# Context matmuls of a target-attention kernel packed by four values of t of one history image instead of two values of two images, with scores and loads in image order

## The chip, the core and the metric

One core of a Trainium2 chip. Times are device microseconds of one launch; the time of the kernel before is the median of three runs, and one more look comes from one profiled execution. Lower is better.

## The reference

For each of 2048 targets there is a history of 200 items of 128 features. Queries come from the target, keys and values from the history, with 4 heads of 32; a mask of 0 and 1 hides items.

```python
q = (target_item @ W_q).reshape(b, H, HD)
k = (history_sequence @ W_k).reshape(b, S, H, HD)
v = (history_sequence @ W_v).reshape(b, S, H, HD)
scores = jnp.einsum('bhd,bshd->bhs', q, k) / SCALE
scores = jnp.where(mask[:, None, :] == 0, NEG, scores)
attn = jax.nn.softmax(scores, axis=-1)
out = jnp.einsum('bhs,bshd->bhd', attn, v).reshape(b, A)
return out @ W_o
```

All is float32; the history alone is 210 MB.

## The kernel before

The weights are merged ahead of the loop: w_qk (W_q by W_k of a head) turns a target into a vector u per head that is multiplied with the raw history, and w_vo (W_v by W_o) is applied to the attention-weighted mean of the raw history. So the history is never projected.

An **image** is a tile hist of 128 partitions by 25 by 128: 16 targets, of which each has 8 partitions (j) with 25 values of t. A **pair** p is two images, i = 0 and 1, that is 32 targets; there are 64 pairs. The images lie in 6 slots, so three pairs are in flight (RING = 3), and a **round** is three pairs with common query and output matmuls. A step of TensorE handles pair q; "ring 0, 1, 2" is q modulo 3. The loop on TensorE runs ring 2, 0, 1; the steps around it are unrolled, and the other engines' programs are unrolled in full. The order on each engine is written out by hand, and semaphores join the engines.

- SyncE loads each image in two parts by t (HALVES, 12 and 13 values, L158), once the slot is free (ctx_done), and the masks (L149) and targets (L171).
- VectorE turns each part of an image in 32x32 blocks (turn, L468) so that features lie on the partitions; three tiles blocks take them. In turn come maximum (L477: mask added, minimum of negated scores), and turn_probs (L486, L488, L492: reciprocal, weights, transpose).
- TensorE, in step(q): place (L277) spreads the probabilities; turn_context (L304) transposes the context of pair q - 1 and sums its partial shares; then, by ring, transpose_target (L247), combine (L252, u of a round) or outputs (L311, result of a round); scores (L263) of pair q + 1, one call per image; context (L294) of pair q. A float32 matmul leaves two records in the trace, for the weight load (PEld) and the matmul each.
- ScalarE: exponent (L392), finish (L410, context out of PSUM), expand (L401, p_pad from the placed probabilities, eight instructions), copy_context (L416), and a copy of the round (L382, L387 or L424).
- GpSimd writes u into its padded tile u_pad (L206) and turns the mask into an addend (L210).

context uses TensorE as eight tiles of 64 rows by 32 columns: alpha picks the half of the rows (and the PSUM tile), and four column groups work side by side. In the kernel before, these are 2 images by 2 values of t (par); each column group collects its own sum, and turn_context adds the two shares of an image by its moving operand par_sel. The 68 idle transposes (L358) run on TensorE ahead of the first scores.

## Time and profile before

| | us |
|---|---|
| median of three runs | 601.32 (596.54 to 606.25) |
| profiled execution | 596.54 |
| its span | 594.7 |
| TensorE busy | 551.6 (93%) |
| VectorE busy | 520.8 (88%) |
| ScalarE busy | 265.9 (45%) |
| GpSimd busy | 306.3 (52%) |

The span is what the profiler recorded from the first to the last instruction; the execution's own time lies 1.8 us above. Busy time is the union of an engine's instructions, so matmuls that overlap count once. The granted clock of TensorE is at full speed in all but a few slices at the start and the last ones.

### The profile page before, as it was taken

The page shows a single profiled execution, that of the slowest core. Times are in us where ns is not written, and L with a number is a line of the kernel's source. Part 1 is how long each engine was busy: PE and PEld are TensorE (multiplying, and loading weights), DVE is VectorE, ACT ScalarE, POOL GpSimd, SP SyncE. Part 2 cuts the span into 40 slices and gives each one's busy share as a digit, 9 for nine tenths or more (in the row PEclk, how much of TensorE's full clock was granted, in tenths as well). Part 3 has the DMA queues.
Part 4 walks back from the last instruction along what each step waited for, and adds up shares of the span by engine and source line. Part 5 has one row for each costly group of instructions (what it writes and reads, how often), then busy time and mean ns, then how long its engine had stood idle before and what let it go on. Part 6 is the DMA issues. An engine that isn't in the chain of part 4 may idle for free.

```text
span 594.7 us, 41652 instructions
## 1 busy us (share of the span) xinstructions
PE 551.6 (93%) x18637; PEld 444.7 (75%) x18637; DVE 520.8 (88%) x577; ACT 265.9 (45%) x909; POOL 306.3 (52%) x1123
## 2 busy tenths in 40 slices
PE   5789789999999999999999999999999999999985
PEld 4666567787777878787787877878787777877865
DVE  4576778999999999999999999999999999999960
ACT  2033334554455445544554455445544554455532
POOL 6535353644637465383744737456383654737300
PEclk9978999999999999999999999999999999999998
DMA  8957879999999999999999999999999999999930
GB/s 314 398 178 249 282 279 406 399 400 403 404 408 399 406 406 404 401 402 404 402 406 402 406 401 402 407 400 409 403 403 402 410 398 402 401 406 401 398 134 7
DMA packets 49807, 219.17 MB, mean 369 GB/s; under 512 B 5888, under 2 KB 16656, under 8 KB 49760
## 3 DMA queue, kind: packets, MB, share of 16 engines
q1 hardware_dynamic: 49056, 217.60, 92.9%
q0 software_dynamic: 704, 1.05, 0.5%
q8 instruction: 16, 0.26, 0.2%
q14 instruction: 31, 0.25, 0.1%
HBM read 217.58 MB, written 1.05 MB: 368 GB/s over the span
## 4 chain that ended last, share of the span: by engine, by line
PE 81%; ACT 8%; issue 5%; DVE 4%; DMA 1%; SPq 1%; POOLq 0%; POOL 0%; DVEq 0%
PE ps_c L294 30%; PE ps_s L263 28%; PE ps_p L277 11%; ACT p_pad L401 8%; PE ps_y L304 4%; PE ps_u L252 3%; PE ps_u L311 3%; DVE blocks L468 3%; PE ps_p L358 2%; DMA w_in<-L_rec_W_o 1%; DVE probs_t L492 1%; DVE weights L488 1%; SPq L149 0%; SPq L158 0%; SPq L143 0%
## 5 line engine op out<-in xcount | busy, mean ns | idle before, releaser
L468 DVE STREAM_TRANSPOSE blocks<-hist 128x1536 f32<-128x1536 f32 (+1 forms) x256 | 455.7, 1814 | 9.0 <-DMA hist<-r_history_sequence 8.7
L206 POOL COPY u_pad<-u_sb 32x32 f32<-32x32 f32 x1024 | 234.2, 229 | 196.2 <-ACT u_sb L387 138.2
L263 PE MATMUL ps_s<-blocks,u_pad 128*32 128x200 f32 x4096 | 198.9, 342 | 14.8 <-ACT p_pad L401 9.7
L294 PE MATMUL ps_c<-hist,p_pad 64*32 64x128 f32 x12800 | 202.2, 272 | 8.7 <-issue 6.5
L294 PEld LDWEIGHTS ps_c<-hist,p_pad 64*32 64x32 f32 x12800 | 183.5, 106 | 30.5 <-issue 28.2
L401 ACT ACTIVATE p_pad<-ps_p,own 128x200 f32<-128x200 f32 x512 | 170.2, 444 | 42.9 <-PE ps_p L277 42.9
L263 PEld LDWEIGHTS ps_s<-blocks,u_pad 128*32 128x32 f32 x4096 | 125.7, 111 | 71.8 <-DVE blocks L468 25.6
L410 ACT COPY ctx_sb<-ps_c 128x128 f32<-128x128 f32 x128 | 27.8, 269 | 139.7 <-PE ps_c L294 139.7
L210 POOL TENSOR_SCALAR bias<-mask 128x200 f32<-128x200 int32 x64 | 56.4, 882 | 61.2 <-DVE neg_max L477 56.7
L392 ACT ACTIVATE probs<-neg_score,neg_max 128x200 f32<-128x200 f32 x64 | 29.6, 463 | 125.9 <-DVE neg_max L477 125.9
L277 PE MATMUL ps_p<-probs_t,place_sel 128*64 128x112 f32 x1024 | 64.0, 267 | 7.9 <-DVE probs_t L492 5.4
L277 PEld LDWEIGHTS ps_p<-probs_t,place_sel 128*64 128x64 f32 x1024 | 50.2, 138 | 24.6 <-DVE probs_t L492 16.5
L477 DVE CUSTOM_DVE_ANT_0 neg_score<-ps_s,bias 128x200 f32<-128x200 f32 x64 | 23.5, 367 | 37.2 <-PE ps_s L263 37.0
L304 PE MATMUL ps_y<-par_sel,ctx_sb 128*128 128x64 f32 x256 | 42.6, 289 | 0.0
L304 PEld LDWEIGHTS ps_y<-par_sel,ctx_sb 128*128 128x128 f32 x256 | 33.8, 192 | 9.2 <-issue 0.3
L492 DVE STREAM_TRANSPOSE probs_t<-weights 128x224 f32<-128x224 f32 x64 | 26.3, 411 | 2.8 <-DVE weights L488 0.2
L416 ACT COPY ctx_t<-ps_y 128x128 f32<-128x128 f32 x64 | 28.0, 437 | 0.1
L252 PE MATMUL ps_u<-x_t,w_qk 128*128 128x96 f32 x176 | 24.8, 286 | 0.9 <-ACT w_qk L430 0.9
L311 PE MATMUL ps_u<-w_vo,ctx_t 128*96 128x128 f32 x176 | 23.5, 277 | 0.5 <-ACT ctx_t L416 0.5
L488 DVE TENSOR_SCALAR weights<-probs,inv_sum 128x200 f32<-128x200 f32 x64 | 21.5, 336 | 2.3
L252 PEld LDWEIGHTS ps_u<-x_t,w_qk 128*128 128x128 f32 x176 | 22.2, 198 | 1.3 <-ACT w_qk L430 1.1
L311 PEld LDWEIGHTS ps_u<-w_vo,ctx_t 128*96 128x96 f32 x176 | 19.9, 163 | 0.8 <-ACT ctx_t L416 0.6
(42 smaller groups left out, 110.4 us busy)
## 6 DMA issues: line engine op xcount, KB each, us to landing
hist<-r_history_sequence SPq DMA_DIRECT2D x128, 832.0 KB, 8.1
hist<-r_history_sequence SPq DMA_DIRECT2D x128, 768.0 KB, 5.8
mask<-r_mask SPq DMA_DIRECT2D x64, 100.0 KB, 6.0
x_sb<-r_target_item SPq DMA_DIRECT2D x21, 48.0 KB, 8.5
out<-out_sb POOLq DMA_DIRECT2D x21, 48.0 KB, 4.7
w_in<-L_rec_W_q SPq DMA_DIRECT2D x1, 64.0 KB, 1.9
w_in<-L_rec_W_k SPq DMA_DIRECT2D x1, 64.0 KB, 2.0
w_in<-L_rec_W_v SPq DMA_DIRECT2D x1, 64.0 KB, 4.5
```

Source lines behind the costliest of these rows:

```text
L206: pool.tensor_copy(to, source[Q * c:Q * c + Q, a]).then_inc(u_pad_ready, 1)
L210: pool.tensor_scalar(bias[p % 2][:, :], mask_sb[p % RING][:, :], 0.0, BIG, ALU.is_equal, ALU.mult).then_inc(bias_ready, 1)
L252: mm = pe.matmul(ps_u[:, h * ROUND:(h + 1) * ROUND], w_qk[:, h, :], x_t[:, :], start=True, stop=True)
L263: mm = pe.matmul(ps_s[ring][Q * b:Q * b + Q, 0:S].rearrange("p (t j) -> p t j", j=J), u_pad[ring][:, i, b, c, :], blocks[slot][:, :, c, J ...
L277: mm = pe.matmul(ps_p[64 * alpha:64 * alpha + 64, 0:4 * TQ * 16].rearrange("p (q x i r) -> p x q i r", q=TQ, x=4, i=2)[:, x], place_sel[:, ...
L294: mm = pe.matmul(ps_c[alpha][at:at + Q, 0:D], p_pad[ring][rows, t + par, i, :], hist[2 * ring + i][rows, t + par, :], start=(t == 0), stop ...
L304: mm = pe.matmul(ps_y[:, 64 * alpha:64 * alpha + 64], ctx_sb[:, alpha, :], par_sel[:, :, :].rearrange("p i r -> p (i r)"), start=True, sto ...
L311: mm = pe.matmul(ps_u[0:ROUND, H * ROUND:H * ROUND + D], ctx_t[:, h, :], w_vo[:, h, :], start=(h == 0), stop=(h == H - 1))
L392: act.activation(probs[p % 2][:, :], neg_score[p % 2][:, :], ACT.Exp, bias=neg_max[:, 0:1], scale=-1.0, accum_out=row_sum[p % 2][:, 0:1]). ...
L401: op = act.activation(p_pad[p % RING][:, :, :, H * k:H * k + H].rearrange("p t i h -> p (t i) h"), source[:, k // 4], ACT.Copy, scale=own[ ...
L468: dve.transpose(blocks[g % BLOCKS][:, t0:t1].rearrange("p t c k -> p (t c k)"), hist[g % SLOTS][:, t0:t1, :].rearrange("p t d -> p (t d)") ...
L492: dve.transpose(probs_t[:, :, :].rearrange("p q r -> p (q r)"), weights[:, :]).then_inc(probs_turned, 1)
```

## The change

Four things are rewritten together.

1. context(ring, i) now handles one image: the four column groups are four values of t, and the images' sums lie beside each other in PSUM (columns i x 128). finish copies 256 elements a partition instead of 128.
2. turn_context has a matmul for each alpha and image, four instead of two, with the selection share_sel of 32 columns that adds four shares. share_sel is made by VectorE, par_sel by GpSimd is gone.
3. The order: in step, scores of image 0 come right behind place, and turn_context comes behind both scores calls and the wait for p_pad (expanded). VectorE turns both parts of image 0, then both of image 1; SyncE loads in that order, and waits for the context of a whole image where it waited for half of both. scores of an image waits for its own two turns alone.
4. 63 idle transposes instead of 68.

```diff
-                for h, (t0, t1) in enumerate(HALVES):
-                    for i in range(2):
-                        g = 2 * p + i
-                        wait(sp, ctx_done, 2 * (p - RING) + h + 1)
+                for i in range(2):
+                    g = 2 * p + i
+                    for h, (t0, t1) in enumerate(HALVES):
+                        wait(sp, ctx_done, g - SLOTS + 1)
...
             def scores(p, ring, i):
-                pe.wait_ge(turned, 4 * p + i + 3)
+                pe.wait_ge(turned, 4 * p + 2 * i + 2)
...
-            def context(ring, half):
-                t0, t1 = HALVES[half]
-                for t in range(t0, t1, 2):
+            def context(ring, i):
+                for t in range(0, T, 4):
                     for alpha in range(2):
                         rows = slice(64 * alpha, 64 * alpha + 64)
-                        for i in range(2):
-                            for par in range(min(2, t1 - t)):
-                                at = Q * (2 * i + par)
-                                mm = pe.matmul(
-                                    ps_c[alpha][at:at + Q, 0:D],
-                                    p_pad[ring][rows, t + par, i, :],
-                                    hist[2 * ring + i][rows, t + par, :],
-                                    start=(t == 0), stop=(t + par + 2 >= T),
-                                )
+                        for x in range(min(4, T - t)):
+                            mm = pe.matmul(
+                                ps_c[alpha][Q * x:Q * x + Q, i * D:(i + 1) * D],
+                                p_pad[ring][rows, t + x, i, :],
+                                hist[2 * ring + i][rows, t + x, :],
+                                start=(t == 0), stop=(t + x + 4 >= T),
+                            )
                 mm.then_inc(ctx_done, 1)

             def turn_context():
                 for alpha in range(2):
-                    mm = pe.matmul(ps_y[:, 64 * alpha:64 * alpha + 64], ctx_sb[:, alpha, :],
-                                   par_sel[:, :, :].rearrange("p i r -> p (i r)"), start=True, stop=True)
+                    for i in range(2):
+                        at = 64 * alpha + Q * i
+                        mm = pe.matmul(ps_y[:, at:at + Q], ctx_sb[:, alpha, i, :], share_sel[:, :],
+                                       start=True, stop=True)
                 mm.then_inc(ctx_t_done, 1)
...
                 place(q)
-                if not first:
-                    pe.wait_ge(ctx_copied, 2 * q)
-                    turn_context()
+                if ahead:
+                    scores(q + 1, (ring + 1) % RING, 0)
...
                 if ahead:
-                    scores(q + 1, (ring + 1) % RING, 0)
-                    pe.wait_ge(expanded, q + 1)
                     scores(q + 1, (ring + 1) % RING, 1)
-                else:
-                    pe.wait_ge(expanded, q + 1)
+                pe.wait_ge(expanded, q + 1)
+                if not first:
+                    pe.wait_ge(ctx_copied, 2 * q)
+                    turn_context()
                 context(ring, 0)
                 context(ring, 1)
...
                 if p < NP:
-                    turn(p, 1, 0)
+                    turn(p, 0, 1)
                 if p >= 1:
                     turn_probs(p - 1)
                 if p < NP:
-                    turn(p, 0, 1)
+                    turn(p, 1, 0)
                     turn(p, 1, 1)
```

TensorE's program in the ring 0 step of the loop, before (matmuls by tiles, weights' columns and streamed columns, and count; the REGISTER_ALU and ISA rows are waits' bookkeeping):

```order
L277 MATMUL ps_p<-probs_t,place_sel 64x7x16 x8
L319 REGISTER_ALU
L304 MATMUL ps_y<-par_sel,ctx_sb 128x64 x2
L252 MATMUL ps_u<-x_t,w_qk 128x96 x4
L257 ISA
L259 ISA
L263 MATMUL ps_s<-blocks,u_pad 32x200 x16
L257 REGISTER_ALU
L263 MATMUL ps_s<-blocks,u_pad 32x200 x16
L294 MATMUL ps_c<-hist,p_pad 32x128 x100
```

And the same step in the changed kernel:

```order
L275 MATMUL ps_p<-probs_t,place_sel 64x7x16 x8
L255 ISA
L257 ISA
L261 MATMUL ps_s<-blocks,u_pad 32x200 x16
L250 MATMUL ps_u<-x_t,w_qk 128x96 x4
L255 REGISTER_ALU
L261 MATMUL ps_s<-blocks,u_pad 32x200 x16
L328 REGISTER_ALU
L302 MATMUL ps_y<-share_sel,ctx_sb 128x32 x4
L290 MATMUL ps_c<-hist,p_pad 32x128 x100
```

The first scores moved up behind place, combine between the halves, and turn_context, now four matmuls, right ahead of context.

VectorE's program in before, from one maximum to the next (blocks and hist with their numbers; an image with an odd number is image 1 of its pair, 1536 elements are the first part and 1664 the second):

```order
L477 ISA neg_score1,neg_max<-ps_s0,bias1 128x200
L477 ISA neg_max 128x1
L468 STREAM_TRANSPOSE blocks0<-hist3 128x1536
L486 RECIPROCAL inv_sum<-row_sum1 128x1
L488 TENSOR_SCALAR weights<-probs1,inv_sum 128x200
L492 STREAM_TRANSPOSE probs_t<-weights 128x224
L468 STREAM_TRANSPOSE blocks2<-hist2 128x1664
L468 STREAM_TRANSPOSE blocks0<-hist3 128x1664
L468 STREAM_TRANSPOSE blocks1<-hist4 128x1536
L477 ISA neg_score0,neg_max<-ps_s1,bias0 128x200
```

And in the changed kernel:

```order
L476 ISA neg_score1,neg_max<-ps_s0,bias1 128x200
L476 ISA neg_max 128x1
L467 STREAM_TRANSPOSE blocks2<-hist2 128x1664
L485 RECIPROCAL inv_sum<-row_sum1 128x1
L487 TENSOR_SCALAR weights<-probs1,inv_sum 128x200
L491 STREAM_TRANSPOSE probs_t<-weights 128x224
L467 STREAM_TRANSPOSE blocks0<-hist3 128x1536
L467 STREAM_TRANSPOSE blocks0<-hist3 128x1664
L467 STREAM_TRANSPOSE blocks1<-hist4 128x1536
L476 ISA neg_score0,neg_max<-ps_s1,bias0 128x200
```

The second part of image 0 (hist2) moved ahead of the three probability instructions, the first part of image 1 (hist3) behind them.

## Rows read from the trace of the kernel before

**Rows 1.** The page: span, busy time of each engine, GB/s in 40 slices.

```profile
span 594.7 us, 41652 instructions
...
PE 551.6 (93%) x18637; PEld 444.7 (75%) x18637; DVE 520.8 (88%) x577; ACT 265.9 (45%) x909; POOL 306.3 (52%) x1123
...
GB/s 314 398 178 249 282 279 406 399 400 403 404 408 399 406 406 404 401 402 404 402 406 402 406 401 402 407 400 409 403 403 402 410 398 402 401 406 401 398 134 7
```

**Rows 2.** The page: the chain that ended last, by engine.

```profile
PE 81%; ACT 8%; issue 5%; DVE 4%; DMA 1%; SPq 1%; POOLq 0%; POOL 0%; DVEq 0%
```

**Rows 3.** Timeline of TensorE, one trip: start, length (us), line, tiles, count.

```profile
332.79 0.99 PE L277 MATMUL ps_p<-probs_t,place_sel 128*64 128x112 f32 x16
333.71 0.66 PE L304 MATMUL ps_y<-par_sel,ctx_sb 128*128 128x64 f32 x4
334.21 1.07 PE L311 MATMUL ps_u<-w_vo,ctx_t 128*96 128x128 f32 x8
335.20 2.98 PE L263 MATMUL ps_s<-blocks,u_pad 128*32 128x200 f32 x64
338.11 3.10 PE L294 MATMUL ps_c<-hist,p_pad 64*32 64x128 f32 x200
341.37 0.99 PE L277 MATMUL ps_p<-probs_t,place_sel 128*64 128x112 f32 x16
...
342.78 0.25 PE L247 MATMUL ps_u<-ident,x_sb 96*128 96x96 f32 x1
343.16 1.56 PE L263 MATMUL ps_s<-blocks,u_pad 128*32 128x200 f32 x32
345.19 1.56 PE L263 MATMUL ps_s<-blocks,u_pad 128*32 128x200 f32 x32 [0.47 <-ACT p_pad L401]
346.68 3.10 PE L294 MATMUL ps_c<-hist,p_pad 64*32 64x128 f32 x200
349.78 0.99 PE L277 MATMUL ps_p<-probs_t,place_sel 128*64 128x112 f32 x16
...
358.21 0.99 PE L277 MATMUL ps_p<-probs_t,place_sel 128*64 128x112 f32 x16
```

**Rows 4.** Timeline of VectorE and ScalarE, another trip, ring 1 step.

```profile
306.44 0.12 DVE L486 RECIPROCAL inv_sum<-row_sum 128x1 f32<-128x1 f32 x1
...
307.30 5.32 DVE L468 STREAM_TRANSPOSE blocks<-hist 128x1664 f32<-128x1664 f32 x3
...
307.46 0.43 ACT L410 COPY ctx_sb<-ps_c 128x128 f32<-128x128 f32 x2 [2.04 <-PE ps_c L294]
...
308.47 2.66 ACT L401 ACTIVATE p_pad<-ps_p,own 128x200 f32<-128x200 f32 x8 [0.57 <-PE ps_p L277]
...
312.88 0.37 DVE L477 CUSTOM_DVE_ANT_0 neg_score<-ps_s,bias 128x200 f32<-128x200 f32 x1 [0.26 <-PE ps_s L263]
...
313.29 0.46 ACT L392 ACTIVATE probs<-neg_score,neg_max 128x200 f32<-128x200 f32 x1 [1.80 <-DVE neg_max L477]
...
314.87 0.12 DVE L486 RECIPROCAL inv_sum<-row_sum 128x1 f32<-128x1 f32 x1
```

**Rows 5.** Weight loads: the page's group of L304, and the timeline of combine's eight.

```profile
L304 PEld LDWEIGHTS ps_y<-par_sel,ctx_sb 128*128 128x128 f32 x256 | 33.8, 192 | 9.2 <-issue 0.3
...
325.73 0.97 PEld L252 LDWEIGHTS ps_u<-x_t,w_qk 128*128 128x128 f32 x8
```

**Rows 6.** The page's groups: context matmuls; busy us, mean ns of one.

```profile
L294 PE MATMUL ps_c<-hist,p_pad 64*32 64x128 f32 x12800 | 202.2, 272 | 8.7 <-issue 6.5
```

**Rows 7.** First history transfer of a pair: issue and landing.

```profile
DMA to landing us min/median/max: 4.6/4.6/4.6
```

**Rows 8.** Waits of SyncE's queue: us in total, times, longest.

```profile
SPq L158 <- PE ps_c L294: 358.3, 66, 9.9
```

**Rows 9.** Timeline of the tail, TensorE, last context.

```profile
583.24 4.64 PE L294 MATMUL ps_c<-hist,p_pad 64*32 64x128 f32 x200 [2.17 <-ACT p_pad L401]
```

**Rows 10.** Groups by line: the idle transposes ahead of the first scores.

```profile
L358 PE MATMUL ps_p<-ident 128*128 128x128 f32 x68 | 9.6, 314 | 0.8 <-ACT w_vo L436 0.8
```

More of the change, by code:

```diff
@@ L35, in target_attention @@
     LOOPS = (NP - 1) // RING - 1
-    IDLE_TURNS = 68
+    IDLE_TURNS = 63
     assert D == P and GROUP * J == P and S == T * J and NP == RING * (LOOPS + 1) + 1
@@ L67, in target_attention @@
         weights = sb("weights", [P, TQ * Q])
-        ctx_sb = sb("ctx_sb", [P, 2, D])
+        ctx_sb = sb("ctx_sb", [P, 2, 2, D])
         ctx_t = sb("ctx_t", [P, H, ROUND])
@@ L80, in target_attention @@
         place_sel = sb("place_sel", [P, 4, 2, B4, J])
-        par_sel = sb("par_sel", [P, 2, Q])
+        share_sel = sb("share_sel", [P, Q])
         ps_s = [ps(f"ps_s{n}", [P, 512]) for n in range(RING)]
@@ L160, in _ @@
                         ).then_inc(hist_loaded[g % SLOTS][h], 16)
-                    if i == 1 and h == 0 and p == 0:
+                    if i == 0 and p == 0:
                         load_mask(0)
-                    if i == 1 and h == 0 and p + 1 < NP:
+                    if i == 0 and p + 1 < NP:
                         load_mask(p + 1)
-                    if p == 0 and h == 0 and i == 1:
+                    if p == 0 and i == 0:
                         for n, w in ((2, w_v), (3, w_o)):
@@ L187, in _ @@
                                  ).then_inc(sel_ready, 1)
-            shares = ident[:, :].rearrange("p (i e r) -> p e i r", i=2, e=2)
-            pool.tensor_tensor(par_sel[:, :, :], shares[:, 0], shares[:, 1], ALU.add).then_inc(sel_ready, 1)
             pool.wait_ge(u_pad_zero, RING)
@@ L211, in mask_bias @@
                                    ALU.is_equal, ALU.mult).then_inc(bias_ready, 1)
-            pool.wait_ge(sel_ready, 3)
+            pool.wait_ge(sel_ready, 2)
             spread(0)
@@ L346, in _ @@
             combine(0)
-            pe.wait_ge(sel_ready, 3)
+            pe.wait_ge(sel_ready, 2)
             pe.wait_ge(vo_loaded, 32)
@@ L396, in expand @@
                 act.wait_ge(placed, p + 1)
-                act.wait_ge(own_ready, 1)
+                act.wait_ge(own_ready, 2)
                 wait(act, ctx_done, 2 * (p - RING) + 2)
@@ L409, in finish @@
                 for alpha in range(2):
-                    act.copy(ctx_sb[:, alpha, :], ps_c[alpha][:, 0:D]).then_inc(ctx_copied, 1)
+                    act.copy(ctx_sb[:, alpha, :, :], ps_c[alpha][:, 0:2 * D].rearrange("p (i d) -> p i d", i=2)).then_inc(ctx_copied, 1)
             def copy_context(p):
@@ L461, in _ @@
                               AX.XY, ALU.add).then_inc(own_ready, 1)
+            dve.tensor_reduce(share_sel[:, :], ident[:, :].rearrange("p (x r) -> p r x", x=4),
+                              AX.X, ALU.add).then_inc(own_ready, 1)
             def turn(p, i, half):
```

## The prediction

> **What bounds the kernel now.** I read the page's busy table first, then the chain of waits, then the steady part of the timeline engine by engine. The span is 594.7 us and the profiled execution took 596.54 us, so 1.8 us lie around the span. The busy table says TensorE 93%, VectorE 88%, and the row of GB/s stands at about 402 from the 7th slice on [rows 1]. Three resources close to their limit need a second view: the chain that ended last runs 81% through TensorE and only 4% through VectorE [rows 2]. The timeline of TensorE shows why [rows 3]. One trip of the loop is three steps: ring 1 from 332.79 to 341.37 (8.58 us), ring 2 to 349.78 (8.41), ring 0 to 358.21 (8.43), together 25.42 us, 8.47 a step. In rings 0 and 1 one group follows the other with no wait. The one real hole is in ring 2: the first half of scores starts at 343.16, the second only at 345.19, although a half needs 1.49 us (345.19 to 346.68); that is 0.54 us, put down to p_pad.
>
> VectorE is nearly as full: from one reciprocal (306.44) to the next (314.87) are 8.43 us, and it idles 0.26 of them, waiting for scores [rows 4]. Its own need is 8.17 us a step. The history is the third limit: a pair is 2 x 128 x 25 x 128 x 4 bytes of history, 3.28 MB, and 0.13 MB of mask, targets and output, 8.4 us at 405 GB/s [rows 1]. So TensorE (8.47 less the hole) leads, and nothing below 8.4 us a step is to be had whatever the change does.
>
> **Weight loads of turn_context.** It goes from 2 matmuls to 4, each with a 128x128 weight load. A float32 matmul leaves two records, so 4 load records become 8. What does one more cost? The order of the timeline tells: four records of L304 take 0.50 us from start to the next group's start (333.71 to 334.21) with 64 columns streamed; eight of L311 take 0.99 (334.21 to 335.20) with 128 [rows 3]. Twice the columns, the same 0.12 us a record: the count of records decides, not the columns. The eight loads of L252 take 0.97 us, one 128x128 load 0.192, so they start (0.97 - 0.19) / 7 = 0.111 us apart [rows 5]. Four more are **+0.44 us a step**. The halved column count (64 to 32) gives nothing back by these rows. Bounds: 0, if the streamed columns decided after all, and 4 x 0.19 = 0.77 if loads did not overlap; I take 0.44, since three groups with different column counts agree on it.
>
> The Trainium skill, "TensorE: Matmul & The Clock Gate", section "LDWEIGHTS", puts a load of P columns at P / 1.2 ns, 107 ns for 128; the trace's 111 ns agrees. The same page, section "Back-to-back issue gap", gives for an isolated matmul N / 2.4 + 2.5 ns, by streamed columns alone; by that rule the change would be nearly free in this group, and that is the second rival below.
>
> **Context.** The same 100 matmuls, but in another pattern. In before, eight tiles (two row groups by four column groups) work in turn: 25 values of t make twelve full rounds of eight and one half round. 200 records take 3.10 us, (3.10 - 0.27) / 199 = 0.0142 us each, 0.23 a round of sixteen records [rows 6]. After, each image makes six full rounds and one of two matmuls (t = 24, one column group). The next image starts on the very tile that still works on t = 24 of the image before, so it waits for the rest of that round: 6 matmuls, 12 records, x 0.0142 = **+0.17 us a step**. Bounds 0 (a tile takes a new matmul at once) to 0.23 (a whole round).
>
> **Scores split and moved.** Scores of image 0 now follow place at once, the combine, outputs or transposes group comes between the halves, and the second half no longer waits for p_pad. Both halves together take 2.91 us (335.20 to 338.11), a half alone 1.49 [rows 3]: the seam costs 2 x 1.49 - 2.91 = **+0.07** in rings 0 and 1; bounds 0 and 0.2. In ring 2 they were apart already. There the hole of **0.54** goes: place starts at 341.37 and p_pad is there at 345.19, 3.82 us later, and the new order has place 0.92, half 1.49, transposes some 0.22, half 1.49, 4.12 us of work to cover it. Cover is short by 0.3 us only; if it went, up to 0.5 us a trip returned. The transposes' slot, 0.38 us for a single matmul of 0.25 (342.78 to 343.16), loses the wait for VectorE's third turn: **-0.15**.
>
> **Who is late next.** Count from the end of the second scores half (A). VectorE: maximum at A + 0.13, 0.30; the new turn(p, 0, 1) about 1.8; ready for the reciprocal at A + 2.2. ScalarE: copy_context now waits for the moved turn_context, A + 0.94, then its copy, one of the three round copies, then exponent 0.46 [rows 4], and the engine's queue holds exponent behind all of them: A + 2.2 to 2.7. The three probability instructions take 0.86 (306.44 to 307.30 [rows 4]), so place's input is there at A + 3.2 to 3.7. TensorE arrives there at A + 0.94 + 3.27 = 4.2. Covered by at least 0.5 us; then VectorE's last two turns end at A + 6.6 to 7.2, TensorE wants them at 6.9 in ring 2 and 7.6 in the others: at most 0.3 us a trip, which I leave in the range. The wider ScalarE copies (256 instead of 128 elements; two now take 0.43) lie in the 0.57 us that it idles before p_pad [rows 4]: nothing.
>
> **SyncE and the slots.** The queue now waits for a whole image's context instead of half of both; either way half of the bytes are freed at mid-context and half at its end. But context starts 0.94 us later after A. A first transfer of a pair lands 4.6 us after issue [rows 7]; freed at A + 2.7, it lands at A + 7.3, and VectorE wants it 1.7 us before the next A. That asks for a step of 9.0 where a ring 2 step would take 8.3; the 0.5 us of slack above takes it up. The wait of the queue for context, 358.3 us in all [rows 8], shows that it stands ready for each release.
>
> **The sum.** Ring 0: 8.43 + 0.44 + 0.17 + 0.07 = 9.11. Ring 1: 8.58 + 0.68 = 9.26. Ring 2: 8.41 + 0.44 + 0.17 - 0.54 - 0.15 = 8.33. Together 26.70 against 25.42: +0.43 a step, 62 steps, +26.5 us. The first and last contexts add 0.3. At the tail, the last step waits 2.17 us for p_pad [rows 9], and turn_context used to lie under that wait; now it comes behind it, 0.50 + 0.44 exposed, and the final turn and its copies add 0.6: +1.6. Five idle transposes fewer at 9.6 / 68 = 0.141 us [rows 10]: -0.7. One reduction on VectorE and one GpSimd instruction less at the start are hidden by the wait for the first history. In all +27.7 us: 596.5 becomes 624.2 against its own execution. The median of the runs before is 601.3, and the three spread over 10 us, so I put the median after at **627 us** (+4 to 5%). About 2% is what a measurement of this kernel can tell from no change.
>
> **Rivals.**
> First, **the order turns against itself**: exponent is queued behind copy_context and the history is freed later, so VectorE becomes the engine that is waited for. It decides once the transfer takes 0.5 us longer than the 4.6, or exponent's input loses the 0.5 us of slack; steps then become about 9.1 to 9.3, +0.65 to 0.85 x 62 = 40 to 53 us, 637 to 652. For it: the queue runs at its limit today, and the transfer just behind the first has nothing in front of it that shrinks. Against: at 9 us a step the queue has 0.6 us of slack it never had. Chance 0.12.
>
> Second, **the added turns are free** (streamed columns decide, as the isolated-gap rule has it): 27.7 - 0.44 x 64 = about 0, so 596 to 603, no change. Against it stand the equal paces of L304 and L311. Chance 0.08.
>
> Third, **faster**: all three TensorE terms vanish and the waits go, 25.42 - 0.69 = 24.73, 8.24 a step; but the history holds it at 8.4, so at most 0.07 x 62 = 4 us there. More could come only from the start, where the slices of 15 us carry only 178 to 282 GB/s between the second and the seventh [rows 1], four slices at about 60% of the later rate: if scores of image 0 ahead of image 1's history removed half of that loss, 12 us would go, 585. Against: each of those steps still waits for both images' scores, exponent and place in the same order. Chance 0.04.
>
> **Numbers.** The forecast has 0.76 and by the bounds of its terms reaches from 610 to 640. The range must leave out 2 in 10 at most: 607 to 644. Slower by over 2%: 0.88; within 2%: 0.08; faster: 0.04.
>
> **What the profile after would show.** Eight L302 load records in about 0.95 us; context 3.25 to 3.35 us instead of 3.10, with a gap near its middle; no p_pad wait in the ring 2 scores; VectorE idle before maximum about 0.7 us a step instead of 0.26; DMA near 380 GB/s instead of 402. I am wrong if the L302 group stays near 0.5 us, or if VectorE shows waits for history or for exponent in the steady part.

## The result and the profile after

The changed kernel takes 626.89 us (median of four runs, 626.34 to 628.51) against 602.93 for the kernel before on the same chip (596.54 to 606.25, four runs): ratio 1.0458, 95% interval 1.0411 to 1.0506. It is slower, and 627 was forecast. The profiled execution took 630.3 us, its span 628.5.

The page of the changed kernel, as in [rows 1] and [rows 2] (span, busy time, GB/s in 40 slices, the instruction queue, the chain by engine):

```profile
span 628.5 us, 42154 instructions
...
PE 595.6 (95%) x18888; PEld 486.1 (77%) x18888; DVE 528.6 (84%) x578; ACT 280.7 (45%) x909; POOL 306.1 (49%) x1122
...
GB/s 317 359 217 275 327 255 366 369 350 376 367 381 379 388 379 372 400 363 387 379 395 376 363 383 392 380 378 373 397 370 379 385 392 377 366 381 388 379 78 7
...
q8 instruction: 17, 0.28, 0.2%
...
PE 88%; DMA 5%; issue 3%; DVE 2%; SPq 1%; ACT 1%; POOLq 0%; POOL 0%; DVEq 0%
```

TensorE is still the longest piece of the chain, 88% now against 81%, and the DMA rate stands at about 380 GB/s instead of 402. The history no longer sets a floor; TensorE has more to do in a step. Its timeline, one trip of the loop, answers to [rows 3]:

```profile
332.06 0.99 PE L275 MATMUL ps_p<-probs_t,place_sel 128*64 128x112 f32 x16
...
334.47 0.30 PE L245 MATMUL ps_u<-ident,x_sb 96*128 96x96 f32 x1
334.70 1.56 PE L261 MATMUL ps_s<-blocks,u_pad 128*32 128x200 f32 x32
336.19 1.08 PE L302 MATMUL ps_y<-share_sel,ctx_sb 128*128 128x32 f32 x8
337.20 3.29 PE L290 MATMUL ps_c<-hist,p_pad 64*32 64x128 f32 x200
340.42 0.99 PE L275 MATMUL ps_p<-probs_t,place_sel 128*64 128x112 f32 x16
...
343.89 1.56 PE L261 MATMUL ps_s<-blocks,u_pad 128*32 128x200 f32 x32
345.38 1.08 PE L302 MATMUL ps_y<-share_sel,ctx_sb 128*128 128x32 f32 x8
346.39 3.29 PE L290 MATMUL ps_c<-hist,p_pad 64*32 64x128 f32 x200
349.61 0.99 PE L275 MATMUL ps_p<-probs_t,place_sel 128*64 128x112 f32 x16
...
358.96 0.99 PE L275 MATMUL ps_p<-probs_t,place_sel 128*64 128x112 f32 x16
```

Ring 2 runs from 332.06 to 340.42 (8.36 us), ring 0 to 349.61 (9.19), ring 1 to 358.96 (9.35), together 26.90 us against 25.42. In ring 2 the second half of scores follows the transposes at once (334.70), where before it waited for p_pad; the hole is gone. turn_context, eight records now, occupies 336.19 to 337.20, 1.01 us instead of 0.50. context starts at 337.20 and place at 340.42, 3.22 us instead of 3.10.

One trip is a sample. Over 51 steps (starts of place in step 8 and step 59: 112.71 and 544.55 before, 114.30 and 574.16 after) a step takes 8.47 us before and **9.02 after**. The spans differ by 33.8 us (628.5 - 594.7): 1.6 up to step 8, 28.0 in the 51 steps, 4.2 behind them. All "mean steps" below are read in this way.

VectorE and ScalarE, from the ring 0 and 1 steps, as in [rows 4]:

```profile
347.70 0.16 DVE L485 RECIPROCAL inv_sum<-row_sum 128x1 f32<-128x1 f32 x1
...
349.71 0.65 ACT L407 COPY ctx_sb<-ps_c 128x256 f32<-128x256 f32 x2 [2.04 <-PE ps_c L290]
...
352.55 1.78 DVE L467 STREAM_TRANSPOSE blocks<-hist 128x1536 f32<-128x1536 f32 x1 [0.40 <-DMA hist<-r_history_sequence]
...
354.69 0.37 DVE L476 CUSTOM_DVE_ANT_0 neg_score<-ps_s,bias 128x200 f32<-128x200 f32 x1 [0.36 <-PE ps_s L261]
```

VectorE's reciprocal comes 2.3 us after the start of turn_context (345.38), place 1.9 us later still, so the exponent queued behind copy_context is not waited for. But before its third turn of the group VectorE now idles 0.40 us for a history transfer, and ahead of maximum 0.36. The two ScalarE copies of the context take 0.65 us instead of 0.43 and end ahead of p_pad. The page's groups, as in [rows 5] and [rows 6], with VectorE's turns beside them:

```profile
L467 DVE STREAM_TRANSPOSE blocks<-hist 128x1536 f32<-128x1536 f32 (+1 forms) x256 | 461.6, 1823 | 39.4 <-DMA hist<-r_history_sequence 37.7
...
L290 PE MATMUL ps_c<-hist,p_pad 64*32 64x128 f32 x12800 | 214.3, 274 | 5.0 <-issue 5.0
...
L302 PEld LDWEIGHTS ps_y<-share_sel,ctx_sb 128*128 128x128 f32 x512 | 62.8, 193 | 22.6 <-issue 19.3
```

The history waits of VectorE grew from 8.7 us (L468 before) to 37.7 us in all. Then the same waits in the steady part, from 100 to 590 us (the kernel before has 0.5 us of them from 100 to 560), the waits of SyncE's queue as in [rows 8], and the landing of one first transfer as in [rows 7]:

```profile
DVE blocks L467 <- DMA hist<-r_history_sequence: 23.8, 51, 2.2
```

```profile
SPq L158 <- PE ps_c L290: 380.3, 66, 9.7
```

```profile
DMA to landing us min/median/max: 4.3/4.3/4.3
```

The transfer is as quick as before (4.3 us against 4.6; over all transfers issued from 200 to 560 us the median is 6.7 us in both kernels). It starts later after scores, since context starts later. The tail and the idle transposes, as in [rows 9] and [rows 10]:

```profile
614.25 1.91 PE L302 MATMUL ps_y<-share_sel,ctx_sb 128*128 128x32 f32 x8 [2.76 <-ACT p_pad L398]
...
616.10 5.56 PE L290 MATMUL ps_c<-hist,p_pad 64*32 64x128 f32 x200
```

```profile
L355 PE MATMUL ps_p<-ident 128*128 128x128 f32 x63 | 9.1, 317 | 0.8 <-ACT w_vo L433 0.8
```

In the last step turn_context waits the 2.76 us for p_pad and then takes 1.85 us itself, in place of 1.01, after which context takes 5.5 us in place of 3.2: the engine had waited, and its granted clock is down (0.58 on the mean over 614 to 622 us, most of it at the lower level of 1.2 GHz). Before, the same last context ran in 4.6 us (mean granted clock 0.66 from 583.2 to 587.9 us) with turn_context hidden under the wait [rows 9]. From the last place to the end it is 18.0 us (610.50 to 628.5) against 15.2 (579.50 to 594.7): the tail cost 2.8 us, not 1.6.

### The profile page after: what moved, and what is told of

Its sections match the earlier page's. It is cut to its first block, busy times and chain, and to the rows that moved or that the text cites. A ratio compares the mean times of both kernels' runs of the same rounds, so it can differ in the third digit from the quotient of the medians.

```text
span 628.5 us, 42154 instructions
## 1 busy us (share of the span) xinstructions
PE 595.6 (95%) x18888; PEld 486.1 (77%) x18888; DVE 528.6 (84%) x578; ACT 280.7 (45%) x909; POOL 306.1 (49%) x1122
## 4 chain that ended last, share of the span: by engine, by line
PE 88%; DMA 5%; issue 3%; DVE 2%; SPq 1%; ACT 1%; POOLq 0%; POOL 0%; DVEq 0%
PE ps_c L290 31%; PE ps_s L261 29%; PE ps_y L302 10%; PE ps_p L275 9%; DMA hist<-r_history_sequence 4%; PE ps_u L250 3%; PE ps_u L309 3%; PE ps_p L355 1%; DVE blocks L467 1%; DMA w_in<-L_rec_W_o 1%; PE ps_u L245 1%; ACT p_pad L398 0%; SPq L158 0%; DVE weights L487 0%; DVE probs_t L491 0%
## 5 line engine op out<-in xcount | busy, mean ns | idle before, releaser
L467 DVE STREAM_TRANSPOSE blocks<-hist 128x1536 f32<-128x1536 f32 (+1 forms) x256 | 461.6, 1823 | 39.4 <-DMA hist<-r_history_sequence 37.7
L290 PE MATMUL ps_c<-hist,p_pad 64*32 64x128 f32 x12800 | 214.3, 274 | 5.0 <-issue 5.0
L261 PE MATMUL ps_s<-blocks,u_pad 128*32 128x200 f32 x4096 | 202.7, 339 | 3.6 <-issue 2.7
L290 PEld LDWEIGHTS ps_c<-hist,p_pad 64*32 64x32 f32 x12800 | 195.9, 106 | 9.2 <-issue 6.6
L261 PEld LDWEIGHTS ps_s<-blocks,u_pad 128*32 128x32 f32 x4096 | 121.2, 110 | 53.0 <-issue 3.8
L407 ACT COPY ctx_sb<-ps_c 128x256 f32<-128x256 f32 x128 | 41.4, 375 | 146.7 <-PE ps_c L290 146.7
L413 ACT COPY ctx_t<-ps_y 128x128 f32<-128x128 f32 x64 | 25.5, 398 | 136.5 <-PE ps_y L302 136.5
L302 PEld LDWEIGHTS ps_y<-share_sel,ctx_sb 128*128 128x128 f32 x512 | 62.8, 193 | 22.6 <-issue 19.3
L302 PE MATMUL ps_y<-share_sel,ctx_sb 128*128 128x32 f32 x512 | 69.8, 280 | 2.8 <-ACT p_pad L398 2.8
L309 PE MATMUL ps_u<-w_vo,ctx_t 128*96 128x128 f32 x176 | 24.5, 282 | 0.5 <-ACT ctx_t L413 0.5
```

Of the source, the lines that this page charges most:

```text
L261: mm = pe.matmul(ps_s[ring][Q * b:Q * b + Q, 0:S].rearrange("p (t j) -> p t j", j=J), u_pad[ring][:, i, b, c, :], blocks[slot][:, :, c, J ...
L290: mm = pe.matmul(ps_c[alpha][Q * x:Q * x + Q, i * D:(i + 1) * D], p_pad[ring][rows, t + x, i, :], hist[2 * ring + i][rows, t + x, :], star ...
L302: mm = pe.matmul(ps_y[:, at:at + Q], ctx_sb[:, alpha, i, :], share_sel[:, :], start=True, stop=True)
L309: mm = pe.matmul(ps_u[0:ROUND, H * ROUND:H * ROUND + D], ctx_t[:, h, :], w_vo[:, h, :], start=(h == 0), stop=(h == H - 1))
L407: act.copy(ctx_sb[:, alpha, :, :], ps_c[alpha][:, 0:2 * D].rearrange("p (i d) -> p i d", i=2)).then_inc(ctx_copied, 1)
L467: dve.transpose(blocks[g % BLOCKS][:, t0:t1].rearrange("p t c k -> p (t c k)"), hist[g % SLOTS][:, t0:t1, :].rearrange("p t d -> p (t d)") ...
```

## Experiments

**The two added matmuls alone.** The kernel before, with turn_context cut into four matmuls and the same streamed columns in all.

```diff
-                    mm = pe.matmul(ps_y[:, 64 * alpha:64 * alpha + 64], ctx_sb[:, alpha, :],
-                                   par_sel[:, :, :].rearrange("p i r -> p (i r)"), start=True, stop=True)
+                    for i in range(2):
+                        at = 64 * alpha + Q * i
+                        mm = pe.matmul(ps_y[:, at:at + Q], ctx_sb[:, alpha, :], par_sel[:, i, :],
+                                       start=True, stop=True)
```

> The kernel before, with turn_context alone cut into four matmuls of 32 streamed columns (the same two stationary operands, each loaded twice); same result, same order, same streamed columns in all. My theory (records of 128x128 weight loads decide, 0.11 to 0.13 us each): L304's group takes 1.0 us instead of 0.50; exposed in rings 0 and 1, in ring 2 swallowed by the 0.54 us hole ahead of the second scores half, so +0.34 us a step, 62 steps, about +21 us, 622 to 626 us. Rival (streamed columns decide, the added loads are free): 600 to 605 us.

Measured: 637, 652, 676 and 702 us, against 596.4 for before; with such scatter no ratio is given. That is above both expectations, and unsteady: in the profiled execution 9 of the 18 trips behind the first took 26.1 to 26.5 us, the others 27 to 39. This number prices something else, which the group of experiments on the program's place below finds, and which the next run takes away.

**The same with 63 idle transposes.**

```diff
-    IDLE_TURNS = 68
+    IDLE_TURNS = 63
```

> The kernel before with turn_context cut into four matmuls, which took 637 to 702 us, with 63 idle transposes instead of 68. Theory: its unsteady excess is the same fetching; the body grew by 24 instructions and the part ahead by 8, so its end ran over; ten instructions less ahead bring it back. A steady 619 to 625 us, a trip of 26.4 us. Rival (something in the added loads is unsteady): 635 us or more.

Measured: 614.7 us, against 598.3, ratio 1.0263 (1.0170 to 1.0356), steady. Its TensorE timeline, from ring 0 and then ring 2:

```profile
335.09 1.08 PE L306 MATMUL ps_y<-par_sel,ctx_sb 128*128 128x32 f32 x8
336.00 1.11 PE L252 MATMUL ps_u<-x_t,w_qk 128*128 128x96 f32 x8
...
351.95 0.99 PE L277 MATMUL ps_p<-probs_t,place_sel 128*64 128x112 f32 x16 [0.15 <-DVE probs_t L494]
...
353.99 1.56 PE L263 MATMUL ps_s<-blocks,u_pad 128*32 128x200 f32 x32
355.76 1.56 PE L263 MATMUL ps_s<-blocks,u_pad 128*32 128x200 f32 x32 [0.21 <-ACT p_pad L403]
...
360.35 0.99 PE L277 MATMUL ps_p<-probs_t,place_sel 128*64 128x112 f32 x16
```

turn_context takes 0.91 us (335.09 to 336.00) instead of 0.50: +0.41, close to the 0.44 of the forecast. In ring 2 the loads are nearly free: the second scores half starts 1.77 us after the first instead of 2.03, the hole shrinks to 0.28, and the step is 8.40 as before. The mean step is 8.74, +0.27 x 62 = 17 us, against 16.4 measured. The time lies 4 us below the range that I expected: I had priced the group at 0.50 more instead of 0.41.

**More streamed columns, the same loads.** The kernel before, two matmuls of 128 columns (the second half of the output is not used).

```diff
-                    mm = pe.matmul(ps_y[:, 64 * alpha:64 * alpha + 64], ctx_sb[:, alpha, :],
-                                   par_sel[:, :, :].rearrange("p i r -> p (i r)"), start=True, stop=True)
+                    mm = pe.matmul(ps_y[:, 128 * alpha:128 * alpha + 128].rearrange("p (w c) -> p w c", w=2),
+                                   ctx_sb[:, alpha, :],
+                                   par_sel[:, :, :].rearrange("p i r -> p (i r)").unsqueeze(1).broadcast_to([P, 2, 64]),
+                                   start=True, stop=True)
```

> The kernel before, with turn_context still two matmuls but each streaming 128 columns instead of 64 (the selection twice, the second copy is not used). My theory: no change, 600 to 605 us, the L304 group stays within 0.1 us of 0.50. Rival (streamed columns decide): the group doubles to 1.0 us and the time rises by some 21 us.

Measured: 597.4 us, ratio 1.0008 (0.9969 to 1.0046). TensorE's timeline, turn_context and the group behind it:

```profile
332.08 0.71 PE L304 MATMUL ps_y<-par_sel,ctx_sb 128*128 128x128 f32 x4
332.62 1.04 PE L313 MATMUL ps_u<-w_vo,ctx_t 128*96 128x128 f32 x8
```

From 332.08 to 332.62: 0.54 us with twice the columns, 0.04 more. The rival that streamed columns decide has fallen; with the run above, the number of matmuls does, each with its full 128x128 load. The Trainium skill, "TensorE: Matmul & The Clock Gate", section "LDWEIGHTS", gives P / 1.2 ns for a load of P columns; eight loads of 128 in 0.97 us, 0.111 us apart, agree with its 107 ns (L252 before, turn_context in the changed kernel).

Whether the width of the load sets this pace is not shown. L311 loads 96 columns, not 128; before, its eight loads take 0.90 us, one 0.163 on the mean, so they start 0.105 us apart, hardly closer:

```profile
308.79 0.90 PEld L311 LDWEIGHTS ps_u<-w_vo,ctx_t 128*96 128x96 f32 x8
```

An estimate by the same rule of the Trainium skill would be 80 ns for 96 columns, so here the measurement differs from it. And no run adds a load without its matmul.

**Two matmuls in the changed kernel.** It leaves out the context of image 1 (image 0's stands in its place).

```diff
-                    for i in range(2):
-                        at = 64 * alpha + Q * i
-                        mm = pe.matmul(ps_y[:, at:at + Q], ctx_sb[:, alpha, i, :], share_sel[:, :],
-                                       start=True, stop=True)
+                    mm = pe.matmul(ps_y[:, 64 * alpha:64 * alpha + 64].rearrange("p (i r) -> p i r", i=2),
+                                   ctx_sb[:, alpha, 0, :],
+                                   share_sel[:, :].unsqueeze(1).broadcast_to([P, 2, Q]),
+                                   start=True, stop=True)
```

> The changed kernel with two matmuls in turn_context instead of four, each streaming 64 columns; it leaves out the context of image 1 (image 0's stands in its place), all else as changed. My theory: the group falls from 1.01 to 0.55 us in every step, 0.46 x 62 = 29 us, to 596 to 600 us; the history's 8.4 us a step is nearly touched. Rival (the loss sits in the order or in VectorE's waits for history, and the group is only where it shows): 610 us or more.

Measured: 961.2 us, against 598.8. Less work, and half as long again. Its instruction queue:

```profile
q8 instruction: 187, 3.06, 1.3%
```

187 packets where the changed kernel has 17. I formed another theory on this: TensorE's loop body is fetched again in every trip, because its place in the program moved. Then idle transposes, which only shift the program, should undo it:

```diff
-    IDLE_TURNS = 63
+    IDLE_TURNS = 68
```

> The kernel with two matmuls in turn_context that took 961 us (it leaves out the context of image 1), with 68 idle transposes instead of 63 ahead of the loop. The idle transposes do nothing but move TensorE's loop body in its program. Theory: the 961 us are TensorE's loop being fetched again in every trip (waits of TensorE that the trace gives to no engine, and 187 packets of the instruction queue against 17), because the shorter program ahead put the body across one more piece of instruction memory; five transposes (ten instructions) put it back where the kernel before has it, and then the price of the four matmuls shows: 0.46 x 62 = 29 us off 627, 596 to 602 us. Rival (the broadcast operand or the two-column-group matmul is slow in itself): 900 us or more again.

Measured: 607.7 us, against 598.3, ratio 1.0159 (1.0067 to 1.0250), with 16 packets. Five matmuls on the identity that compute nothing are worth 353 us here. And the price of the four matmuls shows, TensorE's timeline:

```profile
341.31 0.66 PE L300 MATMUL ps_y<-share_sel,ctx_sb 128*128 128x64 f32 x4
341.90 3.29 PE L290 MATMUL ps_c<-hist,p_pad 64*32 64x128 f32 x200
```

0.59 us instead of 1.01 in the same place; the mean step is 8.62 instead of 9.02, -0.40 x 62 = 25 us (the spans: 628.5 - 604.0 = 24.5). So of the changed kernel's 0.55 us a step, 0.40 is the two added matmuls of turn_context. The time itself missed the expected 596 to 602: a median of 607.7 stands 19 us below the 626.9 of the changed kernel, not 29. I had priced the group at 0.46 instead of 0.40, 4 us; the rest is that the two medians, taken on different chips, lie closer than the two profiled executions.

**Context in strict turn.** The changed kernel, with image 1's first values of t beside t = 24 of image 0, and another column group for each t of image 1.

```diff
+                if i == 0:
+                    for t in range(0, 24, 4):
+                        for alpha in range(2):
+                            for x in range(4):
+                                one(0, alpha, x, t + x)
+                    one(0, 0, 0, 24)
+                    for t in range(3):
+                        one(1, 0, t + 1, t)
+                    mm = one(0, 1, 0, 24)
+                else:
+                    for t in range(3):
+                        one(1, 1, t + 1, t)
+                    for t0 in range(3, T, 4):
+                        for alpha in range(2):
+                            for t in range(t0, min(t0 + 4, T)):
+                                mm = one(1, alpha, (t + 1) % 4, t)
```

Here one(image, alpha, column group, t) is a context matmul.

> The changed kernel with the context matmuls in strict turn over the eight tiles: image 1's first values of t fill the places beside t = 24 of image 0, and image 1 uses column group (t + 1) modulo 4, so that its t = 24 falls on another tile than image 0's. Same matmuls, same result. My theory (a tile takes its next matmul only every eighth place, 0.0285 us each): the last matmul moves from place 108 to 101, -0.20 us a step; the context group falls from 3.22 to about 3.05 us, 614 to 620 us. Rival (the 0.12 us come from something else, such as PSUM or the second image): no change, 625 to 629 us.

Measured: 621.5 us, against 598.8, ratio 1.0408 (1.0349 to 1.0467). TensorE's timeline, context and the next place:

```profile
341.71 3.11 PE L288 MATMUL ps_c<-hist,p_pad 64*32 64x128 f32 x200
344.76 0.99 PE L275 MATMUL ps_p<-probs_t,place_sel 128*64 128x112 f32 x16
```

3.05 us instead of 3.22, as worked out; the mean step is 8.84, -0.17. The median lies 1.5 us above the range I had given, though the mean steps of all three rings fell by the 0.15 to 0.19 that was due. So the same hundred matmuls cost by the order in which tiles are revisited: the changed packing returns to tile (alpha 0, column group 0) two places after its last use. It is 0.12 us of the 0.55.

**The packing with the old order of TensorE.** The changed kernel, with step() as before.

```diff
                 place(q)
-                if ahead:
-                    scores(q + 1, (ring + 1) % RING, 0)
+                if not first:
+                    pe.wait_ge(ctx_copied, 2 * q)
+                    turn_context()
...
                 if ahead:
+                    scores(q + 1, (ring + 1) % RING, 0)
+                    pe.wait_ge(expanded, q + 1)
                     scores(q + 1, (ring + 1) % RING, 1)
-                pe.wait_ge(expanded, q + 1)
-                if not first:
-                    pe.wait_ge(ctx_copied, 2 * q)
-                    turn_context()
+                else:
+                    pe.wait_ge(expanded, q + 1)
```

> The changed kernel with step() of TensorE in the old order (turn_context right behind place, the wait for p_pad between the two scores calls); packing, VectorE's and the loads' order as changed. My theory: the longer turn_context fills most of the ring 2 hole by itself; 0.92 + 1.01 + 0.2 + 1.49 + 1.49 + 3.22 in ring 2, 9.1 and 9.3 in the others, 26.7 us a trip against 26.9: 621 to 627 us, nearly all of the loss. Rival (the order made the loss): 605 to 612 us.

Measured: 622.2 us, against 596.4, ratio 1.0436 (1.0393 to 1.0478). From its ring 2 step on TensorE, and the ring 0 step behind it:

```profile
330.92 1.56 PE L261 MATMUL ps_s<-blocks,u_pad 128*32 128x200 f32 x32
332.69 1.56 PE L261 MATMUL ps_s<-blocks,u_pad 128*32 128x200 f32 x32 [0.21 <-ACT p_pad L399]
...
338.33 1.08 PE L302 MATMUL ps_y<-share_sel,ctx_sb 128*128 128x32 f32 x8
339.25 1.11 PE L250 MATMUL ps_u<-x_t,w_qk 128*128 128x96 f32 x8
340.29 2.91 PE L261 MATMUL ps_s<-blocks,u_pad 128*32 128x200 f32 x64
343.13 3.29 PE L290 MATMUL ps_c<-hist,p_pad 64*32 64x128 f32 x200
```

The second half starts 1.77 us after the first, so only 0.28 us of the old hole of 0.54 are left: the longer turn_context fills it. The means by ring are 8.99, 9.09 and 8.54 for ring 0, 1, 2, against 9.20, 9.35 and 8.50 of the changed kernel. The new order of TensorE therefore gains 0.04 in ring 2 and costs 0.21 and 0.26 in the others, 0.14 us a step or 9 us by the profiled executions (the medians, 622.2 and 626.9, lie 5 us apart). The rows show where: in the old place turn_context takes 0.92 us (338.33 to 339.25) instead of 1.01, and the joined scores 2.84 (340.29 to 343.13) instead of 2.99 in two halves. The packing makes the loss; the order adds to it.

**The new order without the packing.** The kernel before, with the steps of TensorE and VectorE in the new order, its loads and its halves of context as they were.

```diff
-                pe.wait_ge(turned, 4 * p + i + 3)
+                pe.wait_ge(turned, 4 * p + 2 * i + 2)
...
                 place(q)
-                if not first:
-                    pe.wait_ge(ctx_copied, 2 * q)
-                    turn_context()
+                if ahead:
+                    scores(q + 1, (ring + 1) % RING, 0)
...
                 if p < NP:
-                    turn(p, 1, 0)
+                    turn(p, 0, 1)
                 if p >= 1:
                     turn_probs(p - 1)
                 if p < NP:
-                    turn(p, 0, 1)
+                    turn(p, 1, 0)
```

> The kernel before with the new order alone on TensorE and VectorE (scores of image 0 behind place, turn_context behind both scores calls and the wait for p_pad, VectorE image by image), the packing of context and turn_context and the loads as before. My theory: TensorE's own need falls to about 8.29 us a step (the ring 2 hole goes), the history holds it at 8.4; 596 to 603 us, same or up to 1% faster. Rival (the order turns against itself: exponent queued behind copy_context, slots freed later): VectorE waits for exponent or history, 610 us or more.

Measured: 658.7 us, against 596.4, ratio 1.1043 (1.1000 to 1.1085). My theory fell here and the rival held, with one of its two causes. The waits (us in total, times, longest), 100 to 600 us:

```profile
DVE blocks L467 <- DMA hist<-r_history_sequence: 59.1, 47, 2.4
PE ps_p L277 <- DVE probs_t L491: 43.7, 39, 2.2
```

VectorE wants the second part of image 0 first, and that part is freed and loaded only behind the first part of image 1, up to 2.4 us too late; TensorE then waits for probs_t. The other cause, exponent queued behind copy_context, does not show: the same view has no wait of VectorE for exponent. That the order needs the image-wise context, because only that frees image 0 as a whole at mid-context, follows from the two programs; no run adds that release alone.

**The same with lighter transfers.**

```diff
-                            hist[g % SLOTS][:, t0:t1, :], history_v[g * P:(g + 1) * P, t0:t1, :],
+                            hist[g % SLOTS][:, t0:t0 + n, :], history_v[g * P:(g + 1) * P, t0:t0 + n, :],
```

with n = 9 from the fourth pair on; the last values of t of each part are not loaded.

> The kernel with the new order alone (which took 658.7 us), and the same lighter transfers of 9 values of t from the fourth pair on (the last values of t are left out of the load). Theory now: its 62 us of loss are VectorE's waits for the second part of image 0, which arrives behind the first part of image 1; with the bytes cut it comes down to about 8.3 us a step, 590 to 600 us. Rival (exponent queued behind copy_context on ScalarE): it stays at 640 us or more.

Measured: 619.0 us, against 598.8, ratio 1.0335 (1.0251 to 1.0419).

```profile
DVE blocks L468 <- DMA hist<-r_history_sequence: 31.6, 46, 1.4
```

Half right. The mean step falls from 9.53 to 8.91, so the history carried 0.62 us of the 1.06 in bytes; but with 28% fewer of them VectorE still waits 31.6 us. My reading of what is left is the time from the slot's release to the landing, not the rate; this is argued, not shown, as no run moved the release alone. The rival's 640 us did not come, and from 100 to 600 us VectorE waits for exponent once, 0.9 us.

**The changed kernel with lighter transfers.** The same edit.

> The changed kernel with history transfers of 9 values of t instead of 12 and 13 from the fourth pair on (the rest of the tile keeps old data, so the last values are left out of the load, while all arithmetic stays). Some 28% fewer bytes. My theory: VectorE's waits for history go (23.8 us in all), and the time stays within 1%, 621 to 628 us, because TensorE alone sets the step. Rival (the history, freed later, is what holds the changed kernel): 605 to 615 us.

Measured: 623.6 us, against 598.8, ratio 1.0435 (1.0375 to 1.0495).

```profile
DVE blocks L468 <- DMA hist<-r_history_sequence: 5.1, 18, 0.4
```

The steady history waits fall from 23.8 to 5.1 us, and the mean step from 9.02 to 8.97, all of it in ring 2 (8.50 to 8.36). VectorE's new waits are mostly harmless, 3 us of the loss. In the chain that ended last DMA falls from 5% to 1% and TensorE rises from 88% to 94%, so the 5% were no measure of what the transfers cost.

**The idle transposes of the change, undone.** The changed kernel with 68.

```diff
-    IDLE_TURNS = 63
+    IDLE_TURNS = 68
```

> The changed kernel with 68 idle transposes as before (this part alone undone). Theory of the fetch: the body's end runs over as in the four-matmul variant of before, 635 us or more, unsteady, with more than 17 packets of the instruction queue. My prediction's theory (five transposes are worth 0.7 us and nothing else): 627 to 629 us.

Measured: 670 to 693 us in five runs, median 676.1, against 598.3 (by the three lowest, 670 to 676, the ratio is 1.1216, 1.1083 to 1.1349), with 44 packets:

```profile
q8 instruction: 44, 0.72, 0.4%
```

**And done alone.** The kernel before with 63.

> The kernel before with 63 idle transposes instead of 68, nothing else. Theory of the fetch: its loop body begins where that of the 961 us kernel does and has the same length, so it is fetched again in every trip: over 850 us. Rival: 0.7 us less than before, 596 to 602 us.

Measured: 968.8 us (two runs, 965 and 972), against 598.3. The rival, 0.7 us less than before, has fallen. The page:

```profile
span 970.5 us, 41642 instructions
...
PE 645.6 (67%) x18632; PEld 506.2 (52%) x18632; DVE 523.0 (54%) x577; ACT 265.1 (27%) x909; POOL 307.5 (32%) x1123
...
q8 instruction: 187, 3.06, 1.2%
...
PE 65%; issue 32%; ACT 1%; DMA 0%; SPq 0%; DVE 0%; POOLq 0%; POOL 0%; DVEq 0%
```

32% of the chain is issue. TensorE's timeline shows it in the middle of a place group of sixteen records, which needs 0.99 us in the kernel before [rows 3]:

```profile
408.16 0.44 PE L277 MATMUL ps_p<-probs_t,place_sel 128*64 128x112 f32 x1 [5.87 <-issue]
413.81 1.76 PE L277 MATMUL ps_p<-probs_t,place_sel 128*64 128x112 f32 x15 [5.21 <-issue]
```

The first record comes 5.9 us late and the next 5.2 us after it, both waits given to no engine. The pauses also take the granted clock down, to a mean of 0.84 against 0.98 in the kernel before.

## Why the prediction was right, and where it was not

**The bound.** Right that TensorE led before. That the history's floor left next to nothing to gain is argued from the rows; no run takes the history off the kernel before. The rate is 380 GB/s, as forecast.

**turn_context.** Right, in mechanism and nearly in size: forecast 0.44 us a step; alone in the old place 0.41, in the changed kernel 1.01 against 0.50 for the group, of which removing two matmuls gives 0.42 back. The remaining 0.09 is its new place ahead of context: in the old place the changed kernel's four matmuls take 0.92. The prediction's argument from three groups was weaker than it looks, since L311 loads 96 columns and not 128.

**Context.** Right in mechanism, a little high: 0.17 forecast, 0.12 measured in the row; making the tiles turn strictly took 0.17 off.

**Scores split and moved.** Here the working erred and the errors met. The seam was 0.10 instead of 0.07 (341.33 to 342.83 and 343.89 to 345.38, against 2.89 to 2.91 joined); against the joined scores of the same packing it is 0.15. The 0.54 us hole in ring 2 was credited to the order, but the longer turn_context would have filled half of it in the old order too. The new order is not a gain of 0.2 us a step; set against the same packing it costs 0.14.

**Who is late next.** The exponent was covered, as worked out. The history was not: I wrote that the slack would take the later transfers up, and that waits of VectorE for history in the steady part would show me wrong. They are there, 23.8 us, with 0.14 us a ring 2 step exposed, 3 us in all. And VectorE's idle time ahead of maximum was 12.0 us from 100 to 590 us, 0.2 a step and not 0.7, since part of the slack went into those waits: with lighter transfers it is 29.7 us. So the history half of the first rival was at work, at under a tenth of its price.

**The idle transposes.** The step that failed: "-0.7" for five transposes fewer. The row's arithmetic holds (9.1 us against 9.6), but the sum took them for padding alone and asked nothing of where TensorE's loop then lies in its program. With this one part undone the changed kernel takes 676 us, with this one part done to the kernel before it takes 969. The change is neutral here only because both edits come together.

**The sum.** +0.43 us a step forecast, +0.55 measured. By ring it is +0.76 in ring 0 (turn_context 0.51, context 0.12, seam 0.10, combine 0.04), +0.81 in ring 1, and +0.08 in ring 2 (0.51 + 0.12, less the hole of 0.54 and the 0.15 at the transposes, plus 0.14 for the history). Against the profiled execution the forecast was +27.7 us and the profile says +33.8; against the medians it is +24.0. That 627 met 626.9 is in part luck: the terms fall 6 us short, and the scatter of the kernel before, 596 to 606 us, makes up for it. Its medians beside the experiments were 596.4, 598.8 and 598.3 us, and 626.9 is 4.7 to 5.1% above those. The direction owes nothing to that scatter, and the size little.

No version run here beats the kernel before; the one with 128 streamed columns ties with it.

## What to carry to other kernels

On TensorE count the matmuls with a full 128x128 stationary operand, not the streamed columns, when the moving operand is short: two more float32 ones in a step cost 0.4 us with the same columns in all, and twice the columns 0.04. With several small tiles in flight the order of revisits has a price of its own. And an order of work, the order of loads and the release of buffers are one decision: the new order was worth nothing without the packing that frees an image at once. Before an experiment adds or removes instructions around a long loop, look at the instruction queue's packets in its page.

## What the runs showed of the hardware that was not expected

The place of TensorE's loop in its program decides whether it is fetched again. The table counts instructions ahead of the loop and in its body, as weight loads, matmuls and register instructions (the branch, two semaphore instructions of the body and 12 or 13 ahead of it are left out):

| kernel | ahead | body | packets of q8 | us |
|---|---|---|---|---|
| before | 1469 | 1757 | 16 | 603 |
| before, 63 idle transposes | 1459 | 1757 | 187 | 969 |
| before, four matmuls | 1477 | 1781 | 44 | 637 to 702 |
| before, four matmuls, 63 | 1467 | 1781 | 17 | 615 |
| changed | 1467 | 1781 | 17 | 627 |
| changed, 68 idle transposes | 1477 | 1781 | 44 | 676 |
| changed, two matmuls | 1459 | 1757 | 187 | 961 |
| changed, two matmuls, 68 | 1469 | 1757 | 16 | 608 |

A start at 1459 is refetched in each of the 20 trips (170 packets more, 8.5 a trip, 16 KB each by the page), at 1467 or 1469 never; an end at 3258 (1477 + 1781) is refetched now and then, at 3248 never. So a body of 1781 instructions seems just to fit, between one border that lies at 1459 to 1467 and another at 3248 to 3258. That these are the borders of the pieces in which instructions are fetched is my reading; the runs show only four starts, 1459, 1467, 1469 and 1477, with their ends at 3216, 3248, 3226 and 3258. Why the overrun at the end costs a few trips and the one at the start costs all of them stays open.
